# Expert blocks with the second layer two blocks behind, weight halves on GpSimd, and scan decays held in PSUM

## The chip, the cores and the metric

One NeuronCore of a Trainium2 chip. The metric is the device time of one execution in microseconds (us): for the kernel before, the median of three runs. An execution has five engines with instruction streams of their own: TensorE (PE, matrix products and transposes; PEld is its weight load), VectorE (DVE), ScalarE (ACT), GpSimd (POOL) and SyncE (SP, which here only issues DMAs). They meet at semaphores alone: an instruction waits until a counter has reached a value, and another engine's finished instruction counts it up.

## The reference, cut to what matters

All data are float32; x is (4, 512, 512). The output is x after two residual layers.

```python
x = x + ffn0(wkv0(x, side, cond))      # layer 0
x = x + ffn1(wkv1(x, side, cond))      # layer 1

def wkv(r, k, v, w, u, cond):          # k = v = side
    tf = sigmoid(sum(cond, -1))
    decay = exp(-exp(w)) * (0.5 + 0.5 * tf)          # one number per batch row and channel
    ek, ekv = exp(min(k, 30)), exp(min(k, 30)) * v
    # a_t = a_(t-1) * decay + e_t over t, forwards and backwards, for ekv and ek
    nf, df, nb, db = scan(ekv), scan(ek), scan_reversed(ekv), scan_reversed(ek)
    euk = exp(min(u + k, 30))
    num, den = nf + nb - ekv + euk * v, df + db - ek + euk
    return sigmoid(r) * num / max(den, 1e-8) * (0.8 + 0.2 * tf)

def ffn0(t):                           # 16 experts, 2 per token, and one shared expert
    weights, indices = top_k(softmax(t @ gate.T), 2)
    y = sum over experts e of swiglu(t, w1[e], w3[e], w2[e]) * (weight of e for the token)
    return y + swiglu(t, sw1, sw3, sw2)

def swiglu(t, a, b, o): return (silu(t @ a.T) * (t @ b.T)) @ o.T
# ffn1: two layers with quantized operands, silu, gelu and a layer norm between them
```

## The kernel before

Every float32 product is made of three TensorE products: each operand is split into a high part (a ScalarE copy into a rounded float32 type) and a low part (what is left, a subtraction), and high x high, high x low and low x high are added up in PSUM. The low part is the "lower half" of the text below.

The kernel runs as four programs one after the other, each with one stream per engine: a short start, layer 0 (tag m), the expert blocks (tag e) and layer 1 (tag f, untouched by the change).

**Layer 0.** The work has 16 units, 4 batch rows by 4 groups of 128 channels; a unit is a 128 x 512 tile. `mix_dve` is VectorE's part of a unit: four scans (L243 forwards, L246 backwards, for ekv and ek), the two sums L250 and L254, the clamp L258, the reciprocal L261 and the product L265, which releases the unit (`mixed`). The scans read the decay as one element per partition, `decay`, broadcast along 512 elements, and `ev` (the exponentials), both in SBUF. GpSimd makes products for the next units (`prep_pool`), the lower half `xl` of each finished unit (L384), the lower halves of the shared expert's weights in the first batch row (L426) and of its hidden values (`hl`, L390). TensorE transposes each unit and makes the router's logits (`turn`, L624, L630). While batch row b is mixed, the shared expert runs for row b-1: `up` makes the two first-layer products of one hidden tile (48 products for two tiles per unit) into `ps_u`, ScalarE and VectorE make `hf` of them (L458, L516, L520), and after the fourth unit `down` makes the second layer for four tiles of 128 tokens, 18 products each, into `ps_y`, which has two buffers: `down` of tile y waits for the eviction of tile y-2. ScalarE evicts each tile (`evict`, L471), SP stores it. After the last unit VectorE routes (`choose`, `place_rows`, up to L593), GpSimd scatters the tokens to expert slots, and TensorE still has the last row's `up` and `down`.

**Expert blocks.** The slots form 47 blocks of 128 tokens; an expert owns consecutive blocks, and its weights are loaded when a block starts a new expert (`fresh`, `turn`: tables in SBUF that each engine reads into registers with `value_load`). `every_block` writes one body per engine, unrolled over six blocks with a loop around it; a unit of the second WKV layer is spread over three blocks (`part` 0, 1, 2).

- SP (`weights`, `rows_load`, `store`, L773 to L825): the rows of block i+2, the output of block i-2, and the weights two blocks ahead. A weight load waits until the lower half of the expert before has been taken from the same staging buffer (`rawu` for the first layer, `rawd` for the second).
- ScalarE: per block `b_hi(i-1)`, `a_hi(i+1)`, for a new expert the four high halves of its first layer (`split_up`, L877), then the tanh of block i (L901, which in part 2 waits for VectorE's rounding L993), the eviction of block i-1 (L870), and for a new expert the three high halves of the second layer (`split_down`, L885).
- VectorE: per block two table reads, `b_lo(i-1)` (L937), `a_lo(i+1)` (L933), for a new expert the lower halves of the first two of four first-layer pieces (`w_lo`, L953), then `early`, `hidden(i)` (L942, L947) and `late`. `early` and `late` hold the WKV unit: in part 0 L972, L982 and the four scans L968, in part 1 L986, L990, L1008, L1011, L1013, in part 2 L993, L962, L963 and the reciprocal L1016.
- GpSimd (`split`, L831 to L843): for a new expert the lower halves of the other two first-layer pieces (L834) and of the three second-layer pieces (L838).
- TensorE: per block `turn_x(i+1)` (transposes of the next rows), `turn_h(i-1)` (transposes of the hidden values of the block before, L1060), `up(i)` (24 products of 352 columns, L1070) and `down(i-1)` (9 products of 512 columns, L1083). `up` waits for the four lower halves one by one (`lo_count`, L757), `down` for the expert's last one. `ps_1` and `ps_3` have one buffer each, `ps_o` two.

Of the kernel before, what the change touches and what calls it, by code (L numbers as in the profile page):

```python
# [5 lines left out]
P = 128  # L6
F32 = mybir.dt.float32
# [31 lines left out]
def ds(i, n=1):  # L39
    return bass.ds(i, n)  # L40
# [7 lines left out]
def build(nc, xT, kT, x, cond, wu, gate, sw13, sw2, w13, w2, wp, b1, lng, lnb, b2, out,  # L48
          xslots, yslots, yshared):
    with ExitStack() as ctx:  # L50
# [141 lines left out]
        def wkv(s, bufs):  # L192
# [81 lines left out]
        with ExitStack() as st:  # L274
# [8 lines left out]
            load, load_k, prep_dve, prep_act, prep_pool, mix_dve = wkv(s, bufs)  # L283
# [34 lines left out]
            ps_y = st.enter_context(nc.psum_tensor("ps_y", [P, 2, C], F32))  # L318
# [122 lines left out]
            def _(act):  # L441
# [25 lines left out]
                def evict(b, t):  # L467
# [3 lines left out]
                    act.activation(y_sb[:, t % 2], ps_y[:, t % 2], ACT.Copy).then_inc(s["y_evicted"], 1)  # L471
# [38 lines left out]
            def _(dve):  # L510
# [83 lines left out]

                prep_dve(dve, 0)
                prep_dve(dve, 1)
                mix_dve(dve, 0)
# [18 lines left out]
            def _(pe):  # L616
# [31 lines left out]
                def down(b, t):  # L648
                    y = TT * b + t
                    wait(pe, s["y_evicted"], y - 1)  # L650
                    for f in range(SFT):
# [4 lines left out]
                        for i, (l_, r_) in enumerate(((hi, s2h[0:r, f]), (hi, s2l[0:r, f]), (lo, s2h[0:r, f]))):  # L656
                            last = pe.matmul(ps_y[:, t % 2], l_, r_, start=(f == 0 and i == 0),
# [41 lines left out]
        with ExitStack() as st:  # L699
# [3 lines left out]
            NV = 2  # L703
            NG = NU - NV + ND
# [5 lines left out]
            (rawu, rawd, rows_in, hid, gatev, ah, al, bh, bl, ev, uv, fw, bw, piece0), end = place(Ch, [  # L710
                ("rawu", [P, CK, 2 * F], F32), ("rawd", [P, FT, C], F32), ("rows_in", [P, 2, C], F32),
                ("hid", [P, FT * P], F32), ("gatev", [P, F], F32),
                ("ah", [P, 2, CK, P], F32R), ("al", [P, 2, CK, P], F32R),
                ("bh", [P, FT, P], F32R), ("bl", [P, FT, P], F32R),
# [6 lines left out]
            piece = (piece0, piece1)  # L721
            assert end <= Y
# [17 lines left out]
            def every_block(eng, body):  # L740

                R = 2 * PER
                for i in range(R):
                    body(i, i % 2, i // PER, i % PER)
# [755 lines left out]
```

## Time and profile before

| | us |
|---|---|
| three runs: median (lowest to highest) | 1147.54 (1146.23 to 1148.78) |
| the profiled execution: its own time | 1148.22 |
| its span, first to last instruction | 1146.5 |
| granted TensorE clock over the span | 0.896 of 2.4 GHz |

The span is what the profile's rows divide up; 1.7 us of the profiled execution's time lie outside it. "Busy" is the time in which an engine had an instruction running; the recorded length of an instruction includes time in which it is held up after it was issued. The granted clock is 1.00 at 2.4 GHz and 0.5 at 1.2 GHz, so 0.9 in a stretch is a mix of the two.

### The profile page before, as it was taken

Reading aid. Unit: us, or ns where it says so; the run is one execution under the profiler, and the core shown is the slowest. Engines: PE = TensorE matmul, PEld = TensorE weight load, DVE = VectorE, ACT = ScalarE, POOL = GpSimd, SP = SyncE. Lnnn points to the kernel's source line nnn. Section 1 sums busy time; section 2 is a strip of 40 time slices with the busy share of each in tenths; the row PEclk is TensorE's granted clock in tenths of the full one; section 3 lists DMA queues with packets and bytes.
Section 4 is the critical chain, followed back from the end, with each engine's and each line's share of the span. In section 5 each row is a group of like instructions: output and inputs, shape, how many; then the busy total and the mean of one; then the engine's idle time right before and its main releaser. Section 6 shows DMA issues by size and latency. Waiting matters only on the chain. (4 is left out here: it accounts for less than half of the span.)

```text
span 1146.5 us, 15737 instructions
## 1 busy us (share of the span) xinstructions
PE 798.3 (70%) x3931; PEld 612.8 (53%) x3949; DVE 973.8 (85%) x1002; ACT 525.5 (46%) x858; POOL 454.0 (40%) x320
## 2 busy tenths in 40 slices
PE   0114688789699659877977878878943576776764
PEld 0114566658567448776867767777831233333332
DVE  6999997999952069999999999989955799999885
ACT  2323452323112143454443454434413788888884
POOL 3875452544246460344062171243026245542110
PEclk9999888889899879988978989978975799999998
DMA  3225465112022553374453564462239244432111
GB/s 104 81 70 201 156 232 191 65 64 83 1 107 114 206 193 128 134 232 161 156 198 120 189 202 158 163 228 82 83 128 238 57 111 101 104 81 55 36 39 37
DMA packets 66218, 145.82 MB, mean 127 GB/s; under 512 B 7731, under 2 KB 7731, under 8 KB 65907
## 3 DMA queue, kind: packets, MB, share of 16 engines
q1 hardware_dynamic: 56438, 120.02, 31.1%
q0 software_dynamic: 9728, 25.17, 8.8%
q8 instruction: 24, 0.39, 0.1%
q14 instruction: 28, 0.23, 0.1%
HBM read 103.75 MB, written 41.42 MB: 127 GB/s over the span
## 5 line engine op out<-in xcount | busy, mean ns | idle before, releaser
L834 POOL TENSOR_TENSOR wul<-rawu,wuh 128x704 f32 (+1 forms) x32 | 62.8, 1980 | 232.1 <-ACT wuh L877 232.1
L1070 PE MATMUL ps<-wuh,ah 128*128 x376 | 135.5, 360 | 1.3 <-POOL wul L834 0.7
L1070 PE MATMUL ps<-wul,ah 128*128 x376 | 129.4, 344 | 0.0
L1070 PE MATMUL ps<-wuh,al 128*128 x376 | 129.3, 344 | 0.0
L624 PE MATMUL ps_t<-ident,mixed 128*128 128x128 f32 x64 | 14.8, 374 | 121.9 <-DVE mixed L265 121.9
L838 POOL TENSOR_TENSOR wdl<-rawd,wdh 128x512 f32 (+3 forms) x48 | 82.3, 1741 | 25.8 <-ACT wdh L885 25.8
L1398 PE MATMUL ps_i<-wq,xqT 128*128 128x512 bf16 x254 | 64.8, 414 | 31.8 <-DVE pre L1345 30.3
L1070 PEld LDWEIGHTS ps<-wuh,ah 128*128 128x128 f32 x376 | 79.2, 211 | 2.0 <-issue 2.0
L644 PE MATMUL ps_u<-xh,s13h 128*128 128x512 f32 (+1 forms) x192 | 79.0, 411 | 0.0
L1070 PEld LDWEIGHTS ps<-wul,ah 128*128 128x128 f32 x376 | 78.9, 210 | 0.0
L1070 PEld LDWEIGHTS ps<-wuh,al 128*128 128x128 f32 x376 | 77.7, 207 | 0.0
L644 PE MATMUL ps_u<-xl,s13h 128*128 128x512 f32 (+1 forms) x192 | 77.6, 404 | 0.0
L624 PEld LDWEIGHTS ps_t<-ident,mixed 128*128 128x128 f32 x64 | 9.7, 186 | 126.5 <-DVE mixed L265 102.4
L644 PE MATMUL ps_u<-xh,s13l 128*128 128x512 f32 (+1 forms) x192 | 77.3, 403 | 0.0
L1441 PE MATMUL ps_z<-wq,hqT 128*128 128x512 bf16 x241 | 64.0, 424 | 17.5 <-ACT hqT L1235 17.4
L1083 PE MATMUL ps_o<-wdh,bh 128*128 x141 | 60.0, 426 | 22.2 <-DVE bl L937 20.9
L901 ACT ACTIVATE gatev<-ps 128x352 f32<-128x352 f32 x47 | 21.8, 463 | 114.5 <-PE ps L1070 61.3
L390 POOL TENSOR_TENSOR hl<-hf,hh 128x512 fp32r<-128x512 f32 (+1 forms) x24 | 33.4, 1393 | 95.3 <-ACT hh L465 95.1
L870 ACT ACTIVATE y_sb<-ps_o 128x512 f32<-128x512 f32 x47 | 28.1, 597 | 84.9 <-PE ps_o L1083 84.9
L1398 PEld LDWEIGHTS ps_i<-wq,xqT 128*128 128x128 bf16 x256 | 25.8, 105 | 65.9 <-issue 42.4
L1060 PE MATMUL ps_h<-ident,hid 128*128 128x128 f32 x141 | 28.1, 314 | 46.6 <-DVE hid L947 46.4
L384 POOL TENSOR_TENSOR xl<-mixed,xh 128x512 fp32r<-128x512 f32 x16 | 33.4, 2087 | 65.3 <-ACT xh L446 65.3
(214 smaller groups left out, 2537.6 us busy)
## 6 DMA issues: line engine op xcount, KB each, us to landing
rawu<-w SPq DMA_DIRECT2D x64, 352.0 KB, 4.1
rows_in<-xslots SPq DMA_DIRECT2D x47, 256.0 KB, 3.0
yslots<-y_sb SPq DMA_DIRECT2D x47, 256.0 KB, 2.0
xslots<-zero SPq DMA_DIRECT2D x9, 1280.0 KB, 6.9
k_in<-kT SPq DMA_DIRECT2D x32, 256.0 KB, 2.9
raw<-wp SPq DMA_DIRECT2D x16, 512.0 KB, 4.8
rawd<-w SPq DMA_DIRECT2D x32, 256.0 KB, 5.7
piece<-wp SPq DMA_DIRECT2D x16, 512.0 KB, 3.6
```

Source lines behind the costliest of these rows:

```text
L384: pool.tensor_tensor(xl[:, b % 2, c], mixed[:, c % 2], f32(xh[:, b % 2, c]), ALU.subtract).then_inc(s["x_lo"], 1)
L390: pool.tensor_tensor(hl[0:r, f], hf[0:r, f % 2], f32(hh[0:r, f]), ALU.subtract).then_inc(s["h_lo"], 1)
L624: last = pe.transpose(ps_t[:, t], m[:, t * P:(t + 1) * P], ident[:])
L644: last = pe.matmul(ps_u[0:r, f % 2, w], l_, r_[:, b % 2, c], start=(c == 0 and i == 0), stop=(c == CK - 1 and i == 2))
L834: pool.tensor_tensor(buffer(wul, n, j), rawu[:, j], f32(buffer(wuh, n, j)), ALU.subtract).then_inc(s["pool_lo"], 1)
L838: pool.tensor_tensor(buffer(wdl, n, j)[0:r], rawd[0:r, j], f32(buffer(wdh, n, j)[0:r]), ALU.subtract).then_inc(s["pool_lo"], 1)
L870: act.activation(y_sb[:, p], ps_o[:, p], ACT.Copy).then_inc(s["y_evicted"], 1)
L1060: last = pe.transpose(ps_h[:, f], hid[:, f * P:(f + 1) * P], ident[:])
L1070: last = pe.matmul(ps[:, 0:F], l_[:, p, c], r_, start=(c == 0 and k == 0), stop=(c == CK - 1 and k == 2))
L1083: last = pe.matmul(ps_o[:, p], l_[0:r, f], r_, start=(f == 0 and k == 0), stop=(f == FT - 1 and k == 2))
L1398: pe.matmul(ps_i[:, n * C:(n + 1) * C], xqT[:, t % 2, c], w1q[:, 2 * c + n // 2, (n % 2) * C:(n % 2 + 1) * C], start=c == 0, stop=False)
L1441: last = pe.matmul(ps_z[:], hqT[:, k], w2q[:, k // 2, (k % 2) * C:(k % 2 + 1) * C], start=k == 0, stop=k == IK - 1)
```

## The change

Layer 0: the decays are copied once into a PSUM tile `ps_d`, and the scans read them there; `ps_y` gives up one of its two buffers for it, so `down` of tile y waits for the eviction of tile y-1. Expert blocks: the second layer's scans read decays from PSUM too (`ps_d1`); TensorE runs `up(i)`, then `turn_h(i-1)`, then `down(i-2)`; `ps_1` and `ps_3` get two buffers, `ps_o` loses one; `bh` and `bl` get two; all four first-layer lower halves go to GpSimd, so `w_lo` is gone from VectorE and with it VectorE's table reads; the high halves of the second layer are split one block later; rows are loaded three blocks ahead into three buffers, and outputs are stored one block later. ScalarE runs the tanh of block i before `b_hi(i-1)`, and waits before it for `hidden(i-1)`, since `gatev` has one buffer.

The diff, cut to its core:

```diff
@@ mix_dve, layer 0 @@
+                held = ps_d[:, u:u + 1].to_broadcast([P, T])
-                    dve.tensor_tensor_scan(fw[:, j], d.to_broadcast([P, T]), ev[:, p, j], 0.0,
+                    dve.tensor_tensor_scan(fw[:, j], held, ev[:, p, j], 0.0,
...
-                    dve.tensor_tensor_scan(bw[:, j, ::-1], d.to_broadcast([P, T]), ev[:, p, j, ::-1], 0.0,
+                    dve.tensor_tensor_scan(bw[:, j, ::-1], held, ev[:, p, j, ::-1], 0.0,
@@ layer 0 @@
+            ps_d = st.enter_context(nc.psum_tensor("ps_d", [P, B * CK], F32))
-            ps_y = st.enter_context(nc.psum_tensor("ps_y", [P, 2, C], F32))
+            ps_y = st.enter_context(nc.psum_tensor("ps_y", [P, C], F32))
...
+                dve.tensor_copy(ps_d[:], decay[:, 0].rearrange("p b c -> p (b c)")).then_inc(s["held"], 1)
                 prep_dve(dve, 0)
                 prep_dve(dve, 1)
+                dve.wait_ge(s["held"], 1)
                 mix_dve(dve, 0)
...
                 def down(b, t):
-                    wait(pe, s["y_evicted"], y - 1)
+                    wait(pe, s["y_evicted"], y)
@@ expert blocks @@
-            NV = 2
-            NG = NU - NV + ND
+            NG = NU + ND
+            NROWS = 3
...
-            ps_1 = st.enter_context(nc.psum_tensor("ps_1", [P, 512], F32))
-            ps_3 = st.enter_context(nc.psum_tensor("ps_3", [P, 512], F32))
-            ps_o = st.enter_context(nc.psum_tensor("ps_o", [P, 2, C], F32))
+            ps_1 = st.enter_context(nc.psum_tensor("ps_1", [P, 2, 512], F32))
+            ps_3 = st.enter_context(nc.psum_tensor("ps_3", [P, 2, 512], F32))
+            ps_o = st.enter_context(nc.psum_tensor("ps_o", [P, C], F32))
+            ps_d = st.enter_context(nc.psum_tensor("ps_d1", [P, NUNIT], F32))
...
             def lo_count(n, j):
-                return (s["vec_lo"], NV * n + j + 1) if j < NV else (s["pool_lo"], NG * n + j - NV + 1)
+                return s["pool_lo"], NG * n + j + 1
@@ SP @@
-                            sp.wait_ge(s["pool_lo"], NG * before + NU - NV + j + 1)
+                            sp.wait_ge(s["pool_lo"], NG * before + NU + j + 1)
...
-                        rows_load(i + 2, p, False)
+                        rows_load(i + NROWS, part, False)
...
-                        store(i - 2, p)
+                        store(i - 3, 1 - p)
@@ GpSimd @@
-                    for j in range(NV, NU):
+                    for j in range(NU):
                         pool.wait_ge(s["wu_hi"], NU * n + j + 1)
@@ ScalarE @@
-                    if not is_first(i):
-                        b_hi(i - 1)
                     if not is_last(i):
                         a_hi(i + 1, 1 - p, not is_first(i))
                         with act.If(changed > 0):
                             split_up(i + 1, n)
                     if part == PER - 1:
                         act.wait_ge(s["rounded"], u + 1)
                     act.wait_ge(s["up_done"], i + 2)
-                    act.activation(gatev[:], ps_1[:, 0:F], ACT.Tanh, scale=0.5).then_inc(s["tanh"], 1)
                     if not is_first(i):
-                        evict(i - 1, 1 - p)
-                    if not is_last(i):
+                        act.wait_ge(s["hidden"], i)
+                    act.activation(gatev[:], ps_1[:, p, 0:F], ACT.Tanh, scale=0.5).then_inc(s["tanh"], 1)
+                    if not is_first(i):
+                        b_hi(i - 1, 1 - p)
+                    if type(i) is not int or i >= 2:
+                        evict(i - 2, p)
+                    if not is_first(i):
                         with act.If(changed > 0):
-                            split_down(i + 1, n)
+                            split_down(i, n)
@@ VectorE @@
-                def w_lo(i, n):
-                    for j in range(NV):
-                        dve.wait_ge(s["wu_hi"], NU * n + j + 1)
-                        dve.tensor_tensor(buffer(wul, n, j), rawu[:, j], f32(buffer(wuh, n, j)), ALU.subtract).then_inc(s["vec_lo"], 1)
...
                 def scan(u, to, j, back):
-                    d = decay1[:, ds(u)].to_broadcast([P, T])
+                    d = ps_d[:, ds(u)].to_broadcast([P, T])
...
-                        changed = dve.value_load(fresh[0:1, ds(i + 1)], min_val=0, max_val=1)
-                        n = dve.value_load(turn[0:1, ds(i + 1)], min_val=0, max_val=E - 1)
-                    if not is_first(i):
-                        b_lo(i - 1)
-                    if not is_last(i):
                         a_lo(i + 1, 1 - p)
-                        with dve.If(changed > 0):
-                            w_lo(i + 1, n)
                     early(u, pu, part)
-                    hidden(i)
+                    hidden(i, p)
+                    if not is_first(i):
+                        b_lo(i - 1, 1 - p)
                     late(u, pu, part)
@@ TensorE @@
                 def down(i, p, n):
                     pe.wait_ge(s["b_lo"], i + 1)
                     pe.wait_ge(s["pool_lo"], NG * n + NG)
-                    if type(i) is not int or i >= 2:
-                        pe.wait_ge(s["y_evicted"], i - 1)
+                    if not is_first(i):
+                        pe.wait_ge(s["y_evicted"], i)
...
-                        turn_x(i + 1, 1 - p)
+                        turn_x(i + 1, (part + 1) % PER, u + (part + 1) // PER)
+                    held[at] = turn_of(i)
+                    up(i, p, held[at])
                     if not is_first(i):
                         turn_h(i - 1)
-                    up(i, p, n)
-                    if not is_first(i):
-                        down(i - 1, 1 - p, n_before)
+                    if type(i) is not int or i >= 2:
+                        if at - 2 not in held:
+                            held[at - 2] = turn_of(i - 2)
+                        down(i - 2, p, held[at - 2])
```

## Rows read from the trace of the kernel before

**Rows 1.** The page, part 1: span, busy time and its share, instructions.
```profile
span 1146.5 us, 15737 instructions
PE 798.3 (70%) x3931; PEld 612.8 (53%) x3949; DVE 973.8 (85%) x1002; ACT 525.5 (46%) x858; POOL 454.0 (40%) x320
```
**Rows 2.** Busy time by stretch: PE, PEld, DVE, ACT, POOL, granted clock, DMA, GB/s.
```profile
27.00:102.40 75.40, 10.55 (x49) 10.16 (x49) 74.42 (x46) 22.35 (x39) 58.08 (x26) 1.00 0.27 85
102.40:158.50 56.10, 43.00 (x180) 34.04 (x180) 55.23 (x43) 26.69 (x48) 25.15 (x13) 0.91 0.59 210
158.50:240.90 82.40, 65.60 (x265) 50.73 (x265) 72.66 (x58) 28.98 (x52) 33.95 (x18) 0.85 0.37 128
240.90:312.70 71.80, 62.87 (x264) 48.83 (x264) 70.04 (x56) 20.12 (x36) 28.88 (x16) 0.88 0.17 59
312.70:389.10 76.40, 73.47 (x334) 55.45 (x334) 26.67 (x60) 13.86 (x25) 43.25 (x46) 0.98 0.33 129
389.10:843.00 453.90, 358.14 (x1871) 318.07 (x1871) 412.55 (x458) 194.05 (x347) 145.07 (x81) 0.89 0.48 160
```
**Rows 3.** Waits, 27 to 312.7: engine, line, what ended it, us, times, longest.
```profile
PE ps_t L624 <- DVE mixed L265: 120.2, 11, 23.1
...
ACT y_sb L471 <- DMA yshared<-y_sb: 22.0, 2, 13.4
```
**Rows 4.** Waits, 400 to 843.
```profile
PE ps_h L1060 <- DVE hid L947: 46.4, 22, 6.9
...
DVE bl L937 <- issue: 12.5, 12, 1.5
```
**Rows 5.** Single lines: duration in ns, minimum/median/maximum, first and last start.
```profile
L933 DVE TENSOR_TENSOR al<-ps_x,ah x47: 674/681/692, 398.9 to 830.1; 128x512 fp32r<-128x512 f32 x47
...
L982 DVE TENSOR_TENSOR ev<-ev,k_in x16: 683/687/2167, 414.7 to 831.4; 128x512 f32<-128x512 f32 x16
...
L968 DVE TENSOR_TENSOR_SCAN fw<-decay,ev x32: 1197/1219/2250, 417.4 to 834.1; 128x512 f32<-128x512 f32 x32
...
L834 POOL TENSOR_TENSOR wul<-rawu,wuh x32: 1661/1879/2664, 402.2 to 783.9; 128x704 f32 x30, 128x704 fp32r<-128x704 f32 x2
...
L384 POOL TENSOR_TENSOR xl<-mixed,xh x16: 1269/2193/4625, 27.7 to 317.4; 128x512 fp32r<-128x512 f32 x16
```
**Rows 6.** VectorE groups of the whole run, layer 0's scans: busy us, mean ns | idle before.
```profile
L246 DVE TENSOR_TENSOR_SCAN bw<-decay,ev 128x512 f32<-128x512 f32 x32 | 57.8, 1844 | 0.0
...
L243 DVE TENSOR_TENSOR_SCAN fw<-decay,ev 128x512 f32<-128x512 f32 x32 | 52.7, 1687 | 0.0
```
**Rows 7.** PE and ACT in order of time: start us, length us, between two `down` tiles.
```profile
379.35 0.39 PE L657 MATMUL ps_y<-s2l,hh 64*128 64x512 f32 x1
379.58 0.39 PE L657 MATMUL ps_y<-s2h,hl 64*128 64x512 f32 x1
379.91 0.50 PE L657 MATMUL ps_y<-s2h,hh 128*128 128x512 f32 x1
...
380.01 0.60 ACT L471 ACTIVATE y_sb<-ps_y 128x512 f32<-128x512 f32 x1 [3.92 <-PE ps_y L657]
```
**Rows 8.** VectorE groups, 389 to 843, as rows 6.
```profile
L968 DVE TENSOR_TENSOR_SCAN bw<-decay,ev 128x512 f32<-128x512 f32 x32 | 47.6, 1529 | 0.0
L953 DVE TENSOR_TENSOR wul<-rawu,wuh 128x704 f32 (+1 forms) x32 | 45.5, 1460 | 2.3 <-ACT wuh L877 2.2
L968 DVE TENSOR_TENSOR_SCAN fw<-decay,ev 128x512 f32<-128x512 f32 x32 | 45.0, 1448 | 0.0
```
**Rows 9.** VectorE's `a_lo` in order of time, expert blocks.
```profile
440.19 0.68 DVE L933 TENSOR_TENSOR al<-ps_x,ah 128x512 fp32r<-128x512 f32 x1
...
461.70 0.68 DVE L933 TENSOR_TENSOR al<-ps_x,ah 128x512 fp32r<-128x512 f32 x1
...
476.29 0.67 DVE L933 TENSOR_TENSOR al<-ps_x,ah 128x512 fp32r<-128x512 f32 x1
```

More of the change, by code:

```diff
@@ L656, in down @@
                         for i, (l_, r_) in enumerate(((hi, s2h[0:r, f]), (hi, s2l[0:r, f]), (lo, s2h[0:r, f]))):
-                            last = pe.matmul(ps_y[:, t % 2], l_, r_, start=(f == 0 and i == 0),
+                            last = pe.matmul(ps_y[:], l_, r_, start=(f == 0 and i == 0),
                                              stop=(f == SFT - 1 and i == 2))
@@ L801, in store, with body @@
                     sp.dma_start(yslots[ds(i * P, P)], y_sb[:, p]).then_inc(s[f"y_out{p}"], 16)
-                def body(i, p, u, part):
+                def body(i, p, u, part, held, at):
                     ahead = not (type(i) is int and i >= NBLK - 2)
-                    if ahead:
-                        rows_load(i + 2, p, False)
-                    if not (type(i) is int and i < 2):
-                        store(i - 2, p)
+                    if not (type(i) is int and i >= NBLK - NROWS):
+                        rows_load(i + NROWS, part, False)
+                    if not (type(i) is int and i < 3):
+                        store(i - 3, 1 - p)
                     if part == 0 and (type(u) is not int or 1 <= u < NUNIT - 1):
@@ L814, in body @@
                         when_fresh(sp, i + 2, turn_before, weights)
-                for p in range(2):
-                    rows_load(p, p, True)
+                for q in range(NROWS):
+                    rows_load(q, q, True)
                 weights(0, 0)
@@ L823, in _ @@
                 every_block(sp, body)
-                for i in (NBLK - 2, NBLK - 1):
+                for i in range(NBLK - 3, NBLK):
                     store(i, i % 2)
@@ L885, in split_down, with looked_up, body @@
                         act.activation(buffer(wdh, n, j)[0:r], rawd[0:r, j], ACT.Copy).then_inc(s["wd_hi"], 1)
-                def body(i, p, u, part):
+                def looked_up(i):
+                    return (act.value_load(fresh[0:1, ds(i)], min_val=0, max_val=1),
+                            act.value_load(turn[0:1, ds(i)], min_val=0, max_val=E - 1))
+                def body(i, p, u, part, held, at):
                     if not is_last(i):
-                        changed = act.value_load(fresh[0:1, ds(i + 1)], min_val=0, max_val=1)
-                        n = act.value_load(turn[0:1, ds(i + 1)], min_val=0, max_val=E - 1)
-                    if not is_first(i):
-                        b_hi(i - 1)
+                        held[at + 1] = looked_up(i + 1)
+                    if not is_first(i) and at not in held:
+                        held[at] = looked_up(i)
                     if not is_last(i):
+                        changed, n = held[at + 1]
                         a_hi(i + 1, 1 - p, not is_first(i))
@@ L923, in _ @@
                 every_block(act, body)
-                b_hi(NBLK - 1)
+                b_hi(NBLK - 1, (NBLK - 1) % 2)
+                evict(NBLK - 2, (NBLK - 2) % 2)
                 act.wait_ge(s["rounded"], NW)
@@ L1036, in _ @@
                 a_lo(0, 0)
-                w_lo(0, 0)
+                dve.tensor_copy(ps_d[:], decay1).then_inc(s["held"], 1)
                 clip(0, 0)
+                dve.wait_ge(s["held"], 1)
                 every_block(dve, body)
-                b_lo(NBLK - 1)
+                b_lo(NBLK - 1, (NBLK - 1) % 2)
                 early(NUNIT - 1, (NUNIT - 1) % 2, PER - 1)
@@ L1051, in turn_x @@
                     for c in range(CK):
[L1052 removed]
+                        last = pe.transpose(ps_x[:, c], rows_in[:, q, c * P:(c + 1) * P], ident[:])
                     last.then_inc(s["x_turned"], 1)
@@ L1069, in up @@
                             for k, (l_, r_) in enumerate(((ah, hi), (ah, lo), (al, hi))):
-                                last = pe.matmul(ps[:, 0:F], l_[:, p, c], r_, start=(c == 0 and k == 0),
+                                last = pe.matmul(ps[:, p, 0:F], l_[:, p, c], r_, start=(c == 0 and k == 0),
                                                  stop=(c == CK - 1 and k == 2))
@@ L1082, in down @@
                         for k, (l_, r_) in enumerate(((bh, hi), (bh, lo), (bl, hi))):
-                            last = pe.matmul(ps_o[:, p], l_[0:r, f], r_, start=(f == 0 and k == 0),
+                            last = pe.matmul(ps_o[:], l_[0:r, p, f], r_, start=(f == 0 and k == 0),
                                              stop=(f == FT - 1 and k == 2))
```

70 lines of the change are left out of this document (37 added, 33 removed).

## The prediction

> **What bounds the kernel now.** The page's first part comes first: VectorE is busy for 85% of the span, TensorE for 70%, GpSimd for 40% [rows 1]. That is an average, so the next view is busy time by stretch [rows 2]. In the first batch row of layer 0 (27 to 102 us) VectorE is busy for 74.4 of 75.4 us and TensorE for 10.6: nothing but VectorE sets the pace. In the next three stretches both are busy: VectorE 55.2 of 56.1, 72.7 of 82.4, 70.0 of 71.8, TensorE 43.0, 65.6, 62.9. From 312.7 to 389.1 TensorE alone works (73.5 of 76.4). In the expert blocks VectorE is busy for 412.6 of 453.9 us, TensorE for 358.1. The waits agree: in layer 0 TensorE stands 120.2 us for VectorE's finished units [rows 3], in the expert blocks 46.4 us for `hidden` [rows 4], while VectorE waits for little there: 12.5 us end in "issue" before `b_lo`, where the table reads stand.
>
> The third view is the spread of one line's durations [rows 5], and it shows why VectorE is busy so long. `a_lo` (L933) reads one operand in PSUM and one in SBUF: 674 to 692 ns in all 47 cases. L982 has the same width and two SBUF operands: 683 at best, 2167 at worst. The scan L968, two SBUF operands as well, goes from 1197 to 2250. GpSimd's lower halves spread likewise (1661 to 2664, 1269 to 4625). So a VectorE instruction with two SBUF operands and a GpSimd one hold each other up, and one with a PSUM operand is left alone. VectorE is the bound, and part of its busy time is waiting for GpSimd.
>
> **The change, part by part.**
>
> *Scans from PSUM, layer 0.* The 64 scans take 1844 and 1687 ns on average [rows 6] against 1197 undisturbed: 32 x 0.647 + 32 x 0.490 = 36.4 us, 2.27 per unit. The trace has no scan with a PSUM operand; L933 shows that a PSUM operand costs nothing over an SBUF one at equal width (681 against 687 ns median), so I take 1.2 us. The ends: 1.2 from below, and from above twice that, 2.4, if a scan took the PSUM operand at half the rate; 1.2 is nearer, since every PSUM row runs at the SBUF rate. The Trainium skill, page "VectorE: DVE Perf Modes", section "The TRN2 errata", speaks against the edit: it gives a fixed 120 cycles to a VectorE instruction that reads PSUM and 58 to one that reads SBUF, at 0.96 GHz an estimate of 65 ns per scan, which would add 8 us over 128 scans to the sum; the rows on L933 and L982 don't show it.
> Where VectorE alone bounds (five units up to 102.4) all of it counts: -11. In the three units up to 158.5: -7. In the next eight TensorE comes close behind: of its idle time, 16.8 and 8.9 us [rows 2], I let half go, because its work stands between VectorE's units in lumps: -13. GpSimd, freer too, delays the other two-operand instructions less or sooner; zero either way.
>
> *One `ps_y` buffer.* At a tile's end the next product now starts 0.33 us after the last one (379.58 to 379.91), while the eviction runs from 380.01 to 380.61 [rows 7]; it will have to wait for that, until some 380.7: +0.8 us. The first tile of a batch row finds the buffer free, so 12 of 16 tiles pay. The last batch row pays in full, 3 x 0.8 = 2.4; of the other nine half (3.6), as TensorE waits for units there anyway. Two evictions wait 22.0 us in all for the store before them [rows 3]; TensorE used to make one more tile meanwhile (18 products at 0.23 us, 379.35 to 379.58, is 4.1) and now can't: +4. Behind a waiting `down` stand the next `turn` and `up`, for which `hidden` and so the next unit wait. Together +10. Layer 0: -11 - 7 - 13 + 10 = -21.
>
> *Expert blocks without a new expert.* Three of them take 461.70 - 440.19 = 21.5 us, 7.2 per block [rows 9]. VectorE loses its two table reads there: the 12.5 us of "issue" [rows 4], of which I take 11, as TensorE's own body is near: 24 products of 352 columns at 0.16 us (0.23 us for 512, scaled), 9 at 0.23 and seven transposes at a quarter of 0.23 make 6.3 at least, an estimate from [rows 7].
>
> *A new expert.* From the first to the last of 47 `a_lo` 431.2 us pass [rows 5]; 46 blocks at 7.17 would be 330. So the 16 loads (32 halves on L834, two each) cost 101 us, 6.3 each; the loaded block from 461.70 to 476.29 takes 14.6 [rows 9]. Of 6.3, L953 is 2.8 (45.5 / 16), the scans' waiting 1.2 (32 x (0.332 + 0.251) / 16) [rows 8], and 2.3 the rest: other two-operand instructions behind GpSimd, and the tanh behind ScalarE's splits. After: the first two go. GpSimd issues seven halves instead of five, so the rest grows by 7/5 to 3.2, and I add 1.2, because a run of four (4 x 1.66 = 6.6 us) reaches well into the next block. 4.4 instead of 6.3, sixteen times: -30. From below this rest stays at 2.3, from above a load costs what it does now.
>
> *TensorE's new order* hides its waits: `turn_h(i-1)` stands behind `up(i)`, so the 46.4 us fall away, but as VectorE bounds, they are worth nothing alone; what is late next is `hidden`. ScalarE's new wait for `hidden(i-1)` has `b_hi`, the eviction and `split_down` queued behind it; VectorE has run that step a block earlier, so zero; if that cover fails, the tanh and VectorE's next `hidden` move by what is missing, in every block. SP's row loads, a block earlier in three buffers, and its stores, a block later, pass the weight loads; the weights of the second layer wait for lower halves that come a block later, with two blocks to spare: zero. `up` of the very first block waits for four halves in a row on GpSimd instead of two: +2. The extra `down` at the end lies under VectorE's last reciprocal. Expert blocks: -11 - 30 + 2 = -39, cover failures included in the range.
>
> **Sum.** -21 - 39 = -60 on the profiled execution's 1148.2; its median neighbours are 0.7 lower, so 1147.5 - 60, rounded to 1088. A measurement of this kernel tells 0.2%, 2.3 us, from no change.
>
> **The rivals.**
>
> *TensorE and GpSimd take over (17%).* For: TensorE is busy for 63 of 72 us before 312.7; seven halves take GpSimd at least 4 x 1.66 + 3 x 1.27 = 10.4 us, longer than a 7.2 us block, so experts with one block each follow GpSimd's pace, and `up` would wait for the fourth half. Against: GpSimd is busy for 145 of 454 us. Then layer 0 gives -11 - 7 + 10, the loads nothing: -8 - 9 = -17, 1131.
>
> *GpSimd slips under the scans (10%).* Its work finds room beside scans, reciprocals and PSUM instructions, so a load costs 2.3, and layer 0 keeps all of 36 less 6: -30 - 64 - 11, about 1043. Against: VectorE's two-operand instructions follow each other in pairs and threes.
>
> *The scans go on waiting (5%).* `ev` stays in SBUF; if that operand were the one held up, the edit would not do what it says: layer 0 +10, a load 6.0, 1144 or so. Against: `a_lo`, also half in SBUF, never waits.
>
> *A scan from PSUM runs at half rate (6%), slower.* 128 scans at 2.4 us add 154 us to the sum: 1088 + 154 = 1242. It decides from 1.2 + 60 / 128 = 1.67 us per scan on. For: a scan feeds its result back, takes nearly twice the time of L982 at the same width, and no row shows one from PSUM. Against: L933.
>
> **How the numbers follow.** The forecast has 62%, with 1065 to 1112 as its own range (the loads between 2.9 and 5.5, layer 0 between -10 and -33). Taking in most of the first rival and half of the second: 1050 to 1134, which leaves out the last two rivals and the far ends. Faster: forecast, first two rivals and half of the third, 92%; the same 2%; slower 6%.
>
> **What would show it.** All scans at 1.2 us with no second mode; no L953; L982 and its like still up to 2 us; TensorE without waits for `hidden`; `ps_y` products waiting 0.8 us for the eviction in the last batch row; blocks without a load near 6.9, loaded ones near 11. It is wrong if scans are longer than 1.2, if `up` waits for GpSimd in most loads, or if layer 0 ends later than 380.

## The result, and the profile after

The changed kernel takes 1119.95 us (median of 4 runs, 1116.41 to 1122.5) against 1146.88 for the kernel before: ratio 0.9754, 95% interval 0.9737 to 0.9772. The profiled execution took 1120.05 us with a span of 1118.3. The sign was right and the time lies in the range, but the gain is 27 us where 60 were forecast: layer 0 gave nearly what it should, the expert blocks a quarter.

The page's first part, against [rows 1]:

```profile
span 1118.3 us, 15391 instructions
PE 799.5 (71%) x3948; PEld 610.0 (55%) x3949; DVE 917.1 (82%) x971; ACT 525.4 (47%) x858; POOL 452.7 (40%) x352
```

VectorE lost 57 us of busy time, the span only 28: the other half came back as idle time of VectorE (span less busy: 172.7 us before, 201.2 now).

Busy time by stretch, with the columns of [rows 2]; the stretches are those of [rows 2], ended by the same work, and so moved:

```profile
27.00:87.00 60.00, 8.07 (x37) 7.64 (x37) 59.02 (x43) 20.28 (x36) 42.21 (x25) 1.00 0.33 99
87.00:135.80 48.80, 43.66 (x181) 34.79 (x181) 46.40 (x43) 26.63 (x48) 17.85 (x13) 0.90 0.69 241
135.80:215.70 79.90, 61.49 (x265) 47.25 (x265) 62.21 (x58) 29.11 (x52) 23.59 (x18) 0.87 0.37 132
215.70:291.80 76.10, 63.57 (x265) 48.91 (x266) 63.15 (x57) 19.64 (x35) 20.82 (x16) 0.89 0.15 56
291.80:371.00 79.20, 73.93 (x335) 55.33 (x333) 25.82 (x59) 14.28 (x25) 43.66 (x46) 0.98 0.34 130
371.00:811.00 440.00, 349.80 (x1861) 314.31 (x1862) 396.69 (x426) 193.07 (x345) 185.25 (x112) 0.89 0.50 163
```

Against [rows 2] the five stretches of layer 0 differ by -15.4, -7.3, -2.5, +4.3 and +2.8 us: -18 at its end, where -21 was forecast. While VectorE bounds, the gain is full (-15.4 in the first stretch, where -11 was forecast); from the third stretch on neither engine is busy throughout (61.5 and 62.2 of 79.9): the two now wait for each other. The waits from 27 to 291.8 (engine, line, what ended it: us, times, longest) answer to [rows 3]:

```profile
PE ps_t L628 <- DVE mixed L266: 65.0, 9, 13.8
...
PE ps_y L661 <- ACT y_sb L473: 23.0, 6, 12.4
```

TensorE stands 65.0 us for VectorE's units instead of 120.2, and 23.0 us for evictions, 12.4 of them at one of them.

Single lines (duration in ns, minimum/median/maximum; first and last start), against [rows 5]:

```profile
L244 DVE TENSOR_TENSOR_SCAN fw<-ps_d,ev x32: 1186/1203/1221, 12.3 to 279.8; 128x512 f32<-128x512 f32 x32
...
L983 DVE TENSOR_TENSOR_SCAN fw<-ps_d,ev x32: 1195/1205/1216, 395.5 to 802.8; 128x512 f32<-128x512 f32 x32
...
L953 DVE TENSOR_TENSOR al<-ps_x,ah x47: 627/667/692, 377.2 to 798.5; 128x512 fp32r<-128x512 f32 x47
...
L1001 DVE SCALAR_TENSOR_TENSOR fw<-bw,decay,fw x16: 1272/1274/6366, 400.6 to 806.3; 128x1022 f32<-128x1022 f32 x16
...
L1008 DVE TENSOR_SCALAR piece<-piece x16: 677/685/7687, 408.7 to 816.0; 128x1024 f32<-128x1024 f32 x16
```

The scans have lost their second mode: 1221 ns at most, where L968 went to 2250 [rows 5]. The first to the last `a_lo` are 421.3 us apart instead of 431.2, so the expert blocks gained 10 of 39. And two other lines now have far worst cases: L1001, with two SBUF operands, takes up to 6.4 us against a median of 1.27, and L1008, which played no part in the forecast, 7.7 us against 0.685. In the kernel before L1008 was L993; it never ran beside GpSimd's halves and kept its length:

```profile
L993 DVE TENSOR_SCALAR piece<-piece x16: 680/682/689, 434.2 to 843.5; 128x1024 f32<-128x1024 f32 x16
```

Waits in the expert blocks, 371 to 811, against [rows 4]; the last line is SP's queue:

```profile
PE ps L1081 <- POOL wul L844: 65.0, 25, 11.0
ACT wuh L887 <- DMA rawu<-w: 48.2, 23, 11.9
...
DVE gatev L962 <- ACT gatev L917: 21.4, 8, 5.6
...
SPq L792 <- POOL wdl L848: 71.2, 27, 9.9
```

TensorE's 46.4 us for `hidden` [rows 4] are gone, as forecast. In their place it waits 65.0 us for GpSimd's first-layer halves, ScalarE 48.2 for the weights' arrival, VectorE 21.4 for the tanh that follows, and SP's queue stands 71.2 us before the transfers into `rawd`. The place to look is where new experts follow block after block. The timeline of one such stretch, 639 to 664, cut (start, length, engine, line; in brackets the idle time before and what ended it):

```profile
640.74 6.61 POOL L844 TENSOR_TENSOR wul<-rawu,wuh 128x704 f32 x4
...
645.89 2.11 SPq L788 DMA_DIRECT2D rawu<-w  x4
...
650.31 1.64 ACT L887 ACTIVATE wuh<-rawu 128x704 f32 x2 [11.90 <-DMA rawu<-w]
...
655.45 1.67 ACT L895 ACTIVATE wdh<-rawd 128x512 f32 x3
...
656.27 5.33 POOL L848 TENSOR_TENSOR wdl<-rawd,wdh 128x512 f32 x3 [8.92 <-ACT wdh L895]
...
658.16 3.94 SPq L792 DMA_DIRECT2D rawd<-w  x3
...
661.00 7.69 DVE L1008 TENSOR_SCALAR piece<-piece 128x1024 f32<-128x1024 f32 x1
661.57 6.57 POOL L844 TENSOR_TENSOR wul<-rawu,wuh 128x704 f32 x4
662.31 0.33 SPq L797 DMA_DIRECT2D rows_in<-xslots  x1
662.84 0.36 SPq L811 DMA_DIRECT2D yslots<-y_sb  x1
...
663.43 0.66 PE L1081 MATMUL ps<-wuh,ah 128*128 x1 [11.04 <-POOL wul L844]
```

TensorE is idle for 11.04 us until the first of four halves is through (661.57 + about 1.7). The first two of those halves had their data from 652 on (two high halves from 650.31 in 1.64 us), but the four stood behind the second layer's three (656.27), which waited for ScalarE's split at 655.45. That is GpSimd's order. SP meanwhile issues the loads of `rawd` from 658.16 on, as each lower half of the second layer sets its staging buffer free, and everything of the next blocks, rows, stores and the next `rawu`, stands behind it. That is SP's order. The change moved the second layer's split one block later; both queues now meet it in the middle of the next expert's first layer.

### The profile page after: what moved, and what is told of

Same layout as the page of the kernel before. It is cut to its first block and busy times, and to the rows that moved or that the text cites. A ratio compares the mean times of both kernels' runs of the same rounds, so it can differ in the third digit from the quotient of the medians.

```text
span 1118.3 us, 15391 instructions
## 1 busy us (share of the span) xinstructions
PE 799.5 (71%) x3948; PEld 610.0 (55%) x3949; DVE 917.1 (82%) x971; ACT 525.4 (47%) x858; POOL 452.7 (40%) x352
## 5 line engine op out<-in xcount | busy, mean ns | idle before, releaser
L1081 PE MATMUL ps<-wuh,ah 128*128 x376 | 138.1, 367 | 68.6 <-POOL wul L844 65.0
L844 POOL TENSOR_TENSOR wul<-rawu,wuh 128x704 f32 (+1 forms) x64 | 117.1, 1859 | 124.0 <-ACT wuh L887 124.0
L848 POOL TENSOR_TENSOR wdl<-rawd,wdh 128x512 f32 (+3 forms) x48 | 68.5, 1454 | 95.1 <-ACT wdh L895 95.1
L1411 PE MATMUL ps_i<-wq,xqT 128*128 128x512 bf16 x256 | 76.1, 464 | 35.8 <-DVE pre L1358 34.7
L392 POOL TENSOR_TENSOR hl<-hf,hh 128x512 fp32r<-128x512 f32 (+1 forms) x24 | 32.7, 1366 | 96.5 <-ACT hh L467 96.4
L887 ACT ACTIVATE wuh<-rawu 128x704 f32 (+1 forms) x64 | 48.4, 787 | 49.2 <-DMA rawu<-w 48.2
L1411 PEld LDWEIGHTS ps_i<-wq,xqT 128*128 128x128 bf16 x256 | 28.3, 115 | 78.7 <-issue 61.4
L1454 PE MATMUL ps_z<-wq,hqT 128*128 128x512 bf16 x256 | 61.4, 395 | 13.5 <-ACT hqT L1248 13.5
L518 DVE SCALAR_TENSOR_TENSOR th<-th,ps_u 128x512 f32<-128x512 f32 (+1 forms) x24 | 16.4, 683 | 57.5 <-ACT th L460 57.5
L661 PE MATMUL ps_y<-s2h,hh 128*128 128x512 f32 x96 | 43.9, 457 | 27.1 <-ACT y_sb L473 26.5
L1222 POOL TENSOR_TENSOR rstd<-msv,half 128x1 f32<-128x1 f32 x16 | 13.9, 870 | 111.1 <-ACT msv L1273 111.1
```

The costliest lines, as they stand in the source:

```text
L661: last = pe.matmul(ps_y[:], l_, r_, start=(f == 0 and i == 0), stop=(f == SFT - 1 and i == 2))
L844: pool.tensor_tensor(buffer(wul, n, j), rawu[:, j], f32(buffer(wuh, n, j)), ALU.subtract).then_inc(s["pool_lo"], 1)
L848: pool.tensor_tensor(buffer(wdl, n, j)[0:r], rawd[0:r, j], f32(buffer(wdh, n, j)[0:r]), ALU.subtract).then_inc(s["pool_lo"], 1)
L887: act.activation(buffer(wuh, n, j), rawu[:, j], ACT.Copy).then_inc(s["wu_hi"], 1)
L1081: last = pe.matmul(ps[:, p, 0:F], l_[:, p, c], r_, start=(c == 0 and k == 0), stop=(c == CK - 1 and k == 2))
L1411: pe.matmul(ps_i[:, n * C:(n + 1) * C], xqT[:, t % 2, c], w1q[:, 2 * c + n // 2, (n % 2) * C:(n % 2 + 1) * C], start=c == 0, stop=False)
```

## The experiments

**The parts of layer 0.** Two kernels: the kernel before with one `ps_y` buffer alone, and the same with the scans from PSUM too.

```diff
-            ps_y = st.enter_context(nc.psum_tensor("ps_y", [P, 2, C], F32))
+            ps_y = st.enter_context(nc.psum_tensor("ps_y", [P, C], F32))
...
-                    wait(pe, s["y_evicted"], y - 1)
+                    wait(pe, s["y_evicted"], y)
```

> The kernel before with one ps_y buffer instead of two and nothing else. Forecast of this term: 10 us more than before, 1157. Rival (TensorE waits for finished units anyway and the eviction is covered, only the last batch row pays): 3 us more, 1150. Rival on the other side (the waits behind the late evictions lower the granted clock as well): 15 us or more.

> The kernel before with the change's layer 0 alone: scans from PSUM and one ps_y buffer; expert blocks as before. The trace of the changed kernel has layer 0 end at 371.0 instead of 389.0 us. Theory (layer 0 came out as forecast, the missing gain is in the expert blocks): 18 us less than before, about 1129. Rival (layer 0's gain is partly given back later, since expert weights or rows then arrive late): less than 12 us gained.

Measured: 1163.58 us (ratio 1.0146, 1.0107 to 1.0185) and 1127.71 (0.9836, 0.9798 to 0.9873). So one buffer costs 17 us, and the scans are worth 35.9 (1163.58 - 1127.71), as much as the whole 36.4 of their slow mode. Both figures hold in this order: with two buffers the scans were not measured. The waits of the one-buffer kernel bear the 17 out: TensorE stands 23.1 us for evictions instead of 4.8, and for units as long as before (121.3 and 121.9 us), so none of it was covered. The last eviction of each, from single lines as above:

```profile
L471 ACT ACTIVATE y_sb<-ps_y x16: 577/597/599, 175.6 to 407.9; 128x512 f32<-128x512 f32 x16
```
```profile
L473 ACT ACTIVATE y_sb<-ps_y x16: 577/597/599, 153.6 to 371.4; 128x512 f32<-128x512 f32 x16
```

The first is of the one-buffer kernel, the second of the one with the scans: 407.9 and 371.4, where the kernel before has 389.0. The layer-0 part of the change is all here, and its two terms were both too small, in opposite directions.

**The second layer's scans alone**, in the kernel before.

```diff
-                    d = decay1[:, ds(u)].to_broadcast([P, T])
+                    d = ps_d[:, ds(u)].to_broadcast([P, T])
```

> The kernel before with the second WKV layer's scans reading decays from PSUM, nothing else changed (two banks are free there). If the scans' waiting for GpSimd simply goes: 18 us less, 1129. If VectorE's other two-operand instructions inherit the waits: no more than 5 us less. A scan from PSUM that were slower would show as a mode above 1.25 us.

Measured: 1131.42 us, ratio 0.9858 (0.9819 to 0.9896), 15 to 16 us. VectorE's groups from 389 to 843 (busy us, mean ns), against [rows 8]:

```profile
L969 DVE TENSOR_TENSOR_SCAN fw<-ps_d,ev 128x512 f32<-128x512 f32 x32 | 37.3, 1207 | 0.0
L969 DVE TENSOR_TENSOR_SCAN bw<-ps_d,ev 128x512 f32<-128x512 f32 x32 | 37.0, 1197 | 0.0
```

Of 92.6 us 74.3 are left: 18.3 less busy time, of which 15 to 16 reach the time. The neighbours inherited little of the waiting.

**Both layers' scans and one `ps_y`**, without the reordered blocks.

> The kernel before with both layers' scans reading PSUM (and one ps_y buffer) and nothing else of the change. Alone the two parts gave 18.8 and 15 us. If they add up: 1113, below the changed kernel's 1120, so the rest of the change (queue orders, halves on GpSimd, no table reads) costs 7 us. If the rest is worth what was forecast (about 20 us), this one has to come out at 1135 or more.

Measured: 1114.11 us, ratio 0.9703 (0.9677 to 0.9729). The parts add up, and they come out below the whole change (1119.95). So the rest of it (halves moved, table reads gone, three engines and SP reordered), forecast at -11 - 45.5 for L953 + 33.6 for slower halves (16 loads by 0.9 + 1.2) + 2 = -21, costs 6. The missing gain is in that rest.

**GpSimd's halves made short**: in the changed kernel all seven of an expert cover 16 columns, and the rest of the low parts is left out (zero).

```diff
-...tensor_tensor(buffer(wul, n, j), rawu[:, j], ...
+...tensor_tensor(buffer(wul, n, j)[:, 0:16], rawu[:, j, 0:16], ...
... (the second layer's wdl in the same way)
```

> The changed kernel with GpSimd's expert lower halves cut to 16 columns each (the rest of the low parts is left out, set to zero once; waits, order and transfers as they are). Theory (what the expert blocks lose is GpSimd's seven halves, as waits of VectorE and as late halves for TensorE): the 46 blocks from first to last a_lo shrink from 421 to about 335 us and the time to about 1035. Rival (the weights' transfers and SP's order set the pace of runs of new experts): at least 380 us, time about 1080.

Measured: 1073.7 us in one run, between the two and near the rival's 1080; the first and last `a_lo` are 374.1 us apart, where the theory had 335. GpSimd's work is worth 46 us, but even without it waits for transfers stay. Waits from 371 to 766:

```profile
POOL wdl L848 <- ACT wdh L898: 149.5, 42, 12.8
...
ACT wuh L890 <- DMA rawu<-w: 36.4, 18, 9.5
...
SPq L792 <- POOL wdl L848: 52.6, 9, 8.2
```

SP still stands 52.6 us before the transfers into `rawd`, though a half takes next to nothing: GpSimd itself now stands before ScalarE's late split (149.5 us), whatever its own speed. That pointed to the orders.

**GpSimd's order, SP's order, both.** GpSimd takes the next expert's first layer before this one's second; SP issues an expert's second-layer weights one block later, behind the next expert's first layer. Three kernels from the changed one: the first edit alone, the second alone, both.

```diff
 GpSimd
-                split(0, 0)
-                with pool.Fori(1, NBLK) as i:
-                    when_fresh(pool, i, turn, split)
...
+                when_fresh(pool, 1, turn, split_up)
+                with pool.Fori(1, NBLK - 1) as i:
+                    when_fresh(pool, i + 1, turn, split_up)
+                    when_fresh(pool, i, turn, split_down)
...
 SP
                     if ahead:
                         when_fresh(sp, i + 2, turn_before, weights)
+                    if not is_last(i):
+                        when_fresh(sp, i + 1, turn_before, weights_down)
```

> The changed kernel with GpSimd's halves in the order in which ScalarE now makes them: the next expert's first layer before this expert's second layer. Theory (in runs of experts with one block each the moved second-layer split holds up GpSimd's next first-layer halves, and behind SP's wait for it the next transfers): GpSimd's part of that goes, SP's stays: 5 to 20 us less than the changed kernel, 1100 to 1115. Rival (seven halves are too much work whatever their order): the same within 3 us.

> The changed kernel with one edit: SP issues the second layer's weights of a new expert one block later, behind the next expert's first layer; GpSimd keeps the order of the changed kernel (an expert's seven halves in one piece). Theory (the order of SP's queue alone is what the forecast missed): 1090 to 1102 us, SP's wait for `wdl` under 20 us instead of 71, ScalarE's wait for `rawu` under 25 instead of 48. Rival (both orders are needed, because GpSimd finishes an expert's second layer only after it has begun the next block's work): 1110 to 1122, SP's wait still above 50.

> As the one with GpSimd's new order, and SP issues the second layer's weights one block later, behind the next expert's first layer, so that no first-layer transfer stands behind a wait for a second-layer half. Theory: the waits of ScalarE for rawu (48 us) and of TensorE for wul (65 us) fall by more than half; 30 to 45 us less than the changed kernel, 1075 to 1090. Rival (volume): the same within 3 us as with GpSimd's order alone.

| kernel | us | ratio to before | 95% interval |
|---|---|---|---|
| the change | 1119.95 | 0.9754 | 0.9737 to 0.9772 |
| GpSimd's order | 1123.78 | 0.9781 | 0.9757 to 0.9805 |
| SP's order | 1122.82 | 0.9784 | 0.9759 to 0.9808 |
| both | 1090.52 | 0.9506 | 0.9482 to 0.953 |

Either alone gains nothing, against its theory and near its rival's time; both together gain 29.4 us, at the edge of the third theory's range, and its rival (volume) is out. The waits say why, 371 to 811. GpSimd's order alone:

```profile
PE ps L1087 <- POOL wul L844: 34.6, 26, 7.6
...
ACT wuh L893 <- DMA rawu<-w: 55.9, 22, 15.8
...
SPq L792 <- POOL wdl L850: 92.7, 27, 13.0
```

SP's order alone:

```profile
PE ps L1087 <- POOL wul L850: 64.6, 29, 9.1
...
ACT wuh L893 <- DMA rawu<-w: 38.1, 25, 6.3
...
SPq L788 <- POOL wul L850: 42.5, 26, 5.1
...
SPq L795 <- POOL wdl L854: 2.4, 3, 1.3
```

Both, 371 to 789:

```profile
ACT wuh L899 <- DMA rawu<-w: 20.8, 19, 3.3
...
PE ps L1093 <- POOL wul L850: 18.3, 28, 3.2
...
SPq L795 <- POOL wdl L856: 14.8, 11, 3.2
```

With GpSimd's order alone TensorE waits less for `wul` (34.6), but SP still stands before the transfers into `rawd` (92.7) and the next `rawu` comes later still (55.9). With SP's order alone its wait for `wdl` is gone (2.4), but `wul` still stands behind `wdl` on GpSimd (64.6), and SP now waits for `wul` instead: 42.5 us, where the changed kernel has 17.8 and the one with both orders 19.8. Two queues lead to the same `up`, and each is late by itself. With both in order the first and last `a_lo` are 390.2 us apart (379.2 to 769.4), where the forecast's -39 would give 392. A third way, ScalarE's second-layer split back in the block where it stood before, was not tried: with two buffers per weight it would have to wait for `down(i-1)`, which TensorE now runs behind `up(i+1)`. What that would cost is not shown.

**The tanh before the split**, with both orders: ScalarE runs the tanh of block i ahead of `split_up(i+1)`.

```diff
                     if not is_last(i):
                         a_hi(i + 1, 1 - p, not is_first(i))
-                        with act.If(changed > 0):
-                            split_up(i + 1, n)
...
                     act.activation(gatev[:], ps_1[:, p, 0:F], ACT.Tanh, scale=0.5).then_inc(s["tanh"], 1)
+                    if not is_last(i):
+                        changed, n = held[at + 1]
+                        with act.If(changed > 0):
+                            split_up(i + 1, n)
```

> As the one with both new orders, and ScalarE runs the tanh of a block before the next expert's four high halves, so that it doesn't stand behind their transfers. Theory (VectorE's 21 us of waiting for the tanh come from that place in ScalarE's queue): 8 to 15 us less than with the two orders. Rival (the high halves come later by the wait for up, and TensorE waits longer for the lower halves): no gain, or up to 10 us more.

Measured: 1097.95 us (0.9571, 0.9549 to 0.9593), 7.4 slower, as the rival had it. The halves start later, and TensorE's wait for `wul` rises from 18.3 to 43.3 us:

```profile
PE ps L1095 <- POOL wul L850: 43.3, 52, 2.8
```

**What GpSimd still costs.** Both orders, and halves of 16 columns again (the rest of the low parts left out).

> The kernel with both new orders (GpSimd's and SP's, 1090.5 us), with GpSimd's lower halves cut to 16 columns; the rest of the low parts is left out (zero), so one product of three is incomplete. What stays is the time without GpSimd's halves and with SP's queue in order. Theory (VectorE's held-up time of 71 us in the expert blocks and TensorE's 18 us for `wul` both come from GpSimd's halves and now go, the two effects add up with the queue's): 1030 to 1050 us. Rival (the 46 us that narrow halves were worth in the changed kernel were partly the same wait as the queue's): 1060 to 1080.

Measured: 1035.69 us in one run, 55 less. GpSimd's share and the queues' do not overlap: together they are worth 84 us, alone 46 and 29. The sum L1013, which reads two SBUF operands, as a VectorE group from 375 to 790, with whole halves (first fence) and with short ones, where it stands three lines lower:

```profile
L1013 DVE SCALAR_TENSOR_TENSOR fw<-bw,decay,fw 128x1022 f32<-128x1022 f32 x16 | 37.0, 2315 | 0.0
```
```profile
L1016 DVE SCALAR_TENSOR_TENSOR fw<-bw,decay,fw 128x1022 f32<-128x1022 f32 x16 | 20.4, 1276 | 0.0
```

1039 ns more each time, 16 times: this line alone is 16.6 us. In the stage VectorE's busy time falls by 66 us (391.0 to 325.0), more than the whole 55, so VectorE held up beside GpSimd is enough to account for them. How they divide between that and TensorE's 18.3 us for `wul` was not separated.

**Two halves back on VectorE**, with its table reads, both orders kept.

```diff
+                def w_lo(i, n):
+                    for j in range(NV):
+                        dve.wait_ge(s["wu_hi"], NU * n + j + 1)
+                        dve.tensor_tensor(buffer(wul, n, j), ...)
... (w_lo and its two table reads in the body, as in the kernel before)
```

> The kernel with both new orders (1090.5 us) with two of a new expert's four first-layer lower halves back on VectorE, with its two table reads per block, as in the kernel before. Theory (VectorE bounds; the halves cost it 32 x 0.94 = 30 us at their undisturbed length, the table reads about 11, and the shorter GpSimd runs give back 10 to 20 of its 71 held-up us): 1105 to 1120 us. Rival (GpSimd's run of four halves is what blocks hang on, so sharing them is worth more than they cost): 1075 to 1090.

Measured: 1111.33 us (0.9675, 0.9647 to 0.9702), 20.8 slower. This is close to the forecast's rest of -21, undone, and in the theory's range: with the queues in order the move is worth about what the prediction said. VectorE's groups, 375 to 790:

```profile
L986 DVE TENSOR_TENSOR wul<-rawu,wuh 128x704 f32 (+1 forms) x32 | 43.2, 1388 | 3.5 <-ACT wuh L900 3.5
...
L966 DVE TENSOR_TENSOR al<-ps_x,ah 128x512 fp32r<-128x512 f32 x46 | 30.8, 669 | 18.1 <-issue 12.2 <-ACT ah L879 5.9
...
L1019 DVE SCALAR_TENSOR_TENSOR fw<-bw,decay,fw 128x1022 f32<-128x1022 f32 x15 | 23.4, 1559 | 0.0
```

43.2 us of halves and 12.2 of table reads are back, and shorter GpSimd runs give a good part back, L1013's 2315 ns falling to 1559.

**An earlier eviction in layer 0**, both orders kept.

```diff
+                        early_out = 2 if b == 1 and c == CK - 1 else 0
+                        for t in range(early_out):
+                            evict(b - 1, t)
                         if b == 1:
                             sum_abs(4 * c + 2)
                             sum_abs(4 * c + 3)
...
-                            for t in range(TT):
+                            for t in range(early_out, TT):
                                 evict(b - 1, t)
```

> The kernel with both new orders (1090.5 us) and one edit in layer 0: in the fourth unit of batch row 1 ScalarE evicts the first two `ps_y` tiles before its two last weight sums, instead of behind them. Theory (the one buffer of `ps_y` cost 17 instead of 10 us because evictions stand late in ScalarE's order; the longest wait of 10.7 to 12.4 us is that one): that wait falls under 6 us and the time to 1082 to 1088. Rival (VectorE sets the pace there, TensorE would wait for the next unit instead): 1089 to 1092, TensorE's waits for `mixed` longer by what the eviction's are shorter.

Measured: 1086.36 us (0.9471, 0.9451 to 0.9491), the fastest that does the whole work. The time is in the theory's range; the longest wait, 6.8 us, is not quite under its 6. TensorE's waits for the eviction, 27 to 375:

```profile
PE ps_y L664 <- ACT y_sb L473: 20.3, 11, 6.8
```

With both orders alone it was 24.6 in all and 10.7 at most. The waits for units do not grow in return (65.3 us, 66.5 without the edit), and the last eviction starts at 367.8, where the change and nine kernels with the same layer 0 have it between 371.0 and 375.2. So some 4 us of the 17 that one buffer costs are this one place in ScalarE's order. The intervals of this ratio and of the one with both orders overlap; that the gain is real rests on the moved stage as well.

## Why the prediction was right in sign and wrong in size

**Scans, layer 0** (-31 forecast): -35.9. The reasoning from `a_lo` was right, a PSUM operand frees the scan. The share was mis-sized: only part of the 36.4 us was let count in the eight units where TensorE comes close behind, and in the end as much as all of it came through. VectorE's other instructions, put at zero, gained a little too: between the two one-buffer kernels its busy time in layer 0 falls by 40 us (316.3 to 276.1), 36 of them in the scans. The scans' medians are 1219 ns before (second layer) and 1205 after. By the figures of the Trainium skill, page "VectorE: DVE Perf Modes", section "The TRN2 errata", a scan would be an estimated 65 ns longer; the trace doesn't agree, its scans from PSUM are 1185 to 1221 ns.

**One `ps_y` buffer** (+10): +17. Mis-sized. The last batch row pays as forecast (five waits, 3.4 us, none above 0.7). But the two late evictions were put at 4 us together, and in the change one alone keeps TensorE 12.4 us. It stands in ScalarE's order behind the next unit's work and four weight sums; the last two of these, one of which waits 3.3 us for its data, are 5.6 us of it (147.8 to 153.4); the kernel with the earlier eviction starts it at 147.7. The error was to price the missing buffer as one tile of work instead of as the distance to the eviction in ScalarE's order. That layer 0 as a whole came out near its forecast, -18 for -21, is luck: two terms were too small, with opposite signs.

**Blocks without a load** (-11): three take 435.35 - 414.76 = 20.6 us, 0.9 less than before; forecast was 0.7 (11 / 46 = 0.24 per block, three times). This term was right.

**Loads** (-30) and **SP's step** (zero): here it failed. By the forecast's own reckoning, with 46 blocks at 6.86, a load costs 6.6 us in the change ((421.3 - 315.7) / 16), not 4.4, and gains nothing on the 6.3 before; with both orders it costs 4.7. A load that stands alone comes near its price in the change too: three blocks with one take 25.6 us (435.35 to 460.95), 5.0 more than three without. Close together they cost more, up to 18.5 us from one `a_lo` to the next (483.57 to 502.03). The same three blocks, in the change and with both orders:

```profile
634.95 0.63 DVE L953 TENSOR_TENSOR al<-ps_x,ah 128x512 fp32r<-128x512 f32 x1
...
677.31 0.69 DVE L953 TENSOR_TENSOR al<-ps_x,ah 128x512 fp32r<-128x512 f32 x1 [1.72 <-ACT ah L866]
```
```profile
615.36 0.63 DVE L965 TENSOR_TENSOR al<-ps_x,ah 128x512 fp32r<-128x512 f32 x1
...
648.02 0.69 DVE L965 TENSOR_TENSOR al<-ps_x,ah 128x512 fp32r<-128x512 f32 x1 [0.51 <-ACT ah L878]
```

That is 42.4 against 32.7 us. These three blocks and one stretch of fourteen (460.95 to 602.16, 141.2 us against 120.9) hold 30 of the 31.1 us by which the two kernels differ between first and last `a_lo`. The step that failed is the sentence that "the weights of the second layer wait for lower halves that come a block later, with two blocks to spare: zero". The two blocks are there for a lone expert. Where each block starts a new one, the wait stands in SP's queue before the next expert's first layer, and on GpSimd in the same place, and there is nothing to spare. Its price, by the kernel with both orders, is 29.4 us of the 33 missing. The rest of the sum then holds as a whole: 1090.5 against 1088, and 390.2 us between first and last `a_lo` against 392.

**The rivals.** "TensorE and GpSimd take over" named the right place (experts with one block each, `up` waiting for a late half) and gave 1131 for it, but by the wrong mechanism: GpSimd's pace, with loads worth nothing and layer 0 at -8. It isn't its pace: the same seven halves in another order, with SP's queue in order, give 1090.5. That scans go on waiting, or run at half rate, is excluded by their 1221 ns at most. That GpSimd slips under the scans came half true: layer 0 kept as much as all 36.4 us, but in the expert blocks GpSimd's halves cost 55 us even now.

**What would show it.** The scans, the missing L953 and the missing waits for `hidden` came as written; layer 0 ended at 371, before the 380 given as its limit; `up` waiting for GpSimd was named as a sign of failure, and it is there, 65.0 us. "Loaded ones near 11" holds for a load alone (10.6 us, 435.35 to 445.93), and "up to 2 us" for L982's like does not: L1001 goes to 6.4.

## What to carry to other kernels

Whoever moves a step one block later should write down each queue in which it stands, and what stands behind it, for the densest stretch of the data and not for the average one; a wait costed at zero because "there are blocks to spare" has to be checked where there are none. If two queues lead to the same instruction, repairing one may show nothing, as here: an edit without effect doesn't clear the suspect, try both. And when a buffer is given up, its price is the lateness of the instruction that frees the other one, read from that engine's order.

## What the runs showed of the hardware

A VectorE instruction that GpSimd holds up doesn't wait for one GpSimd instruction only. L1008 has one SBUF operand, a `tensor_scalar` on `piece`, and takes 0.685 us undisturbed. It started at 661.00, while the last of GpSimd's second-layer halves was running (to 661.60); the four first-layer halves followed without a gap to 668.14, and L1008 ended at 668.69. It waited out the whole run. The Trainium skill, page "SBUF — State Buffer", section "Who interferes with whom", has the one that issues second blocked until the other's instruction is finished; the trace agrees that it is blocked, but here for the rest of one instruction and four more. L1001, with two SBUF operands, did the same, 6.4 us at most where the kernel before, with shorter runs, has 2.7 (L986); and with both orders the same line, L1013, took 10.3 us beside eight halves in a row (from 626.09). So the length of a GpSimd run sets the worst case of its neighbours. And it is not two-operand instructions alone that wait, as the prediction had it: L1008 has one. The scans, with one operand in PSUM, keep their length beside the same runs (1221 ns at most).

The granted clock of the expert blocks rose when TensorE's long idle times went: 0.89 in the change, 0.94 with both orders, for nearly the same busy time (349.8 and 351.4 us; the second stretch ends some 7 us further into layer 1). Behind the 11.04 us pause shown above it was 0.50, the lower of its two levels, from 663.4 to 669.0, and 1.00 from 669.4 to 674.0; the products of `up` followed each other 0.29 us apart at the one and about 0.16 at the other. Busy time by stretch, both orders:

```profile
371.00:789.00 418.00, 351.39 (x1883) 306.17 (x1882) 390.96 (x430) 195.52 (x348) 190.33 (x112) 0.94 0.54 172
```

TensorE's idle time before `up` falls there from 65.0 to 18.3 us; how much of the gain is the clock was not taken apart.
